# One-hot rows with a batch's columns innermost in a routed mixture-of-experts kernel

## What was changed

`hot_r` is laid out as (place, column) in place of (column, place), so that the batch's eight columns are innermost, and is made by one two-source comparison of 2048 elements per batch instead of eight comparisons with a per-partition scalar. `hot_c` and `hot_q` are laid out in groups of four columns, columns innermost; `hot_q` is made in two operations. `values` is transposed to match. The iotas hold their numbers repeated eight or four times; they are made later in POOL's order, behind the inverse RMS, with a semaphore of their own, and `iota_r` lies in a part of `w_lo` that is not yet in use. TensorE reads `hot_r` with a stride of 8 elements and `hot_q` with a stride of 4.

```diff
-        iota_r = sb("iota_r", [P, T], F16)
-        iota_c = sb("iota_c", [P, TILES], F16)
+        iota_c = sb("iota_c", [P, TILES, RUN], F16)
...
-        hot_c = take(BATCH * TILES).bitcast(F16).rearrange("p (r n c) -> p r n c", r=2, n=BATCH)
-        hot_r = take(BATCH * T).bitcast(F16).rearrange("p (r n c) -> p r n c", r=2, n=BATCH)
-        hot_q = take(3 * BATCH * TILES).bitcast(F16).rearrange("p (r n v c) -> p r n v c", r=2, n=BATCH, v=3)
+        hot_c = take(BATCH * TILES).bitcast(F16).rearrange("p (r g c n) -> p r g c n", r=2, n=RUN, c=TILES)
+        hot_r = take(BATCH * T).bitcast(F16).rearrange("p (r c n) -> p r c n", r=2, n=BATCH)
+        hot_q = take(3 * BATCH * TILES).bitcast(F16).rearrange("p (r g v c n) -> p r g v c n", r=2, n=RUN, v=3, c=TILES)
...
+        iota_r = w_lo[:, WE:WE + T * BATCH].rearrange("p (c n) -> p c n", n=BATCH)
...
-            pool.iota(iota_r[:, :], pattern=[[1, T]], base=0, channel_multiplier=0,
-                      allow_small_or_imprecise_dtypes=True).then_inc(s_const, 1)
-            pool.iota(iota_c[:, :], pattern=[[1, TILES]], base=0, channel_multiplier=0,
-                      allow_small_or_imprecise_dtypes=True).then_inc(s_const, 1)
...
             for c in range(4):
                 inverse_rms(c)
+            pool.iota(iota_r, pattern=[[1, T], [0, BATCH]], base=0, channel_multiplier=0,
+                      allow_small_or_imprecise_dtypes=True).then_inc(s_iota, 1)
+            pool.iota(iota_c[:, :, :], pattern=[[1, TILES], [0, RUN]], base=0, channel_multiplier=0,
+                      allow_small_or_imprecise_dtypes=True).then_inc(s_iota, 1)
             pool.wait_ge(s_norm, 1)
...
+            dve.wait_ge(s_iota, 2)
             for b in range(2 * J // BATCH):
                 ns = slice(b * BATCH, (b + 1) * BATCH)
                 if b >= 2:
                     dve.wait_ge(s_inv, b - 1)
-                for n in range(BATCH):
-                    at_n = b * BATCH + n
-                    dve.tensor_scalar(hot_r[:, b % 2, n, :], iota_r[:, :], row_f[:, at_n:at_n + 1], None, ALU.is_equal)
-                link(dve.tensor_tensor(hot_c[:, b % 2], iota_c[:, :].unsqueeze(1).to_broadcast([P, BATCH, TILES]),
-                                       tile16[:, ns].unsqueeze(2).to_broadcast([P, BATCH, TILES]), ALU.is_equal))
-                ins = dve.tensor_tensor(hot_q[:, b % 2],
-                                        hot_c[:, b % 2].unsqueeze(2).to_broadcast([P, BATCH, 3, TILES]),
-                                        values[:, ns, :].unsqueeze(3).to_broadcast([P, BATCH, 3, TILES]), ALU.mult)
+                dve.tensor_tensor(hot_r[:, b % 2], iota_r, row16[:, ns].unsqueeze(1).to_broadcast([P, T, BATCH]),
+                                  ALU.is_equal)
+                link(dve.tensor_tensor(hot_c[:, b % 2], iota_c[:, :, :].unsqueeze(1).to_broadcast([P, RUNS, TILES, RUN]),
+                                       tile16[:, ns].rearrange("p (g n) -> p g n", n=RUN).unsqueeze(2)
+                                       .to_broadcast([P, RUNS, TILES, RUN]), ALU.is_equal))
+                for g in range(RUNS):
+                    gs = slice(b * BATCH + g * RUN, b * BATCH + (g + 1) * RUN)
+                    ins = dve.tensor_tensor(hot_q[:, b % 2, g],
+                                            hot_c[:, b % 2, g].unsqueeze(1).to_broadcast([P, 3, TILES, RUN]),
+                                            values[:, :, gs].unsqueeze(2).to_broadcast([P, 3, TILES, RUN]), ALU.mult)
                 ins.then_inc(s_hot, 1)
...
-                        ins = nc.tensor.matmul(ps_slots[:, u, :], hot_r[:, b % 2, n, u * P:(u + 1) * P],
-                                               hot_q[:, b % 2, n].rearrange("p v c -> p (v c)"),
+                        ins = nc.tensor.matmul(ps_slots[:, u, :], hot_r[:, b % 2, u * P:(u + 1) * P, n],
+                                               hot_q[:, b % 2, n // RUN, :, :, n % RUN].rearrange("p v c -> p (v c)"),
```

More of the change, by code:

```diff
@@ L55 @@
 BATCH = 8
+RUN = 4
+RUNS = BATCH // RUN
 HALF = CHUNK // 2
@@ L136, in build_moe @@
         restart = sb("restart", [P, E * J], F32)
-        values = sb("values", [P, 2 * J, 3], F16)
+        values = sb("values", [P, 3, 2 * J], F16)
         rms_tmp = sb("rms_tmp", [P, J], F32)[:, :]
@@ L184, in build_moe @@
         code, pad, pos_f, wsum = (take(COLS).rearrange("p (u t) -> p u t", u=SUB) for _ in range(4))
-        tile16, row_f = take(J).bitcast(F16), take(2 * J)
+        tile16, row16 = (take(J).bitcast(F16) for _ in range(2))
+        take(J)
         pairs = area[:, at[0]:at[0] + 2 * E * J]
-        hot_c = take(BATCH * TILES).bitcast(F16).rearrange("p (r n c) -> p r n c", r=2, n=BATCH)
-        hot_r = take(BATCH * T).bitcast(F16).rearrange("p (r n c) -> p r n c", r=2, n=BATCH)
-        hot_q = take(3 * BATCH * TILES).bitcast(F16).rearrange("p (r n v c) -> p r n v c", r=2, n=BATCH, v=3)
+        hot_c = take(BATCH * TILES).bitcast(F16).rearrange("p (r g c n) -> p r g c n", r=2, n=RUN, c=TILES)
+        hot_r = take(BATCH * T).bitcast(F16).rearrange("p (r c n) -> p r c n", r=2, n=BATCH)
+        hot_q = take(3 * BATCH * TILES).bitcast(F16).rearrange("p (r g v c n) -> p r g v c n", r=2, n=RUN, v=3, c=TILES)
         assert at[0] <= J * H
@@ L237, in build_moe @@
         s_const = sem("s_const")
+        s_iota = sem("s_iota")
         s_cid = sem("s_cid")
@@ L552, in high_parts @@
                     ins.then_inc(s_whi, 1)
-            act.wait_ge(s_const, 8)
+            act.wait_ge(s_const, 6)
             act.wait_ge(s_ssq, J)
@@ L652, in _ @@
             link(dve.memset(ej(restart[:, :])[:, :, 0:1], 0.0))
-            dve.wait_ge(s_const, 8)
+            dve.wait_ge(s_const, 6)
             link(dve.tensor_scalar(tokv[P // 2:P, :], tokv[P // 2:P, :], 1.0, None, ALU.add))
             for k in range(2):
-                dve.tensor_copy(values[:, k * J:(k + 1) * J, 0], tokv[:, :])
+                dve.tensor_copy(values[:, 0, k * J:(k + 1) * J], tokv[:, :])
             def small_inputs():
@@ L763, in _ @@
             link(dve.tensor_scalar(slot_i, slot_i, T.bit_length() - 1, None, ALU.logical_shift_right))
-            dve.tensor_copy(row_f, part_i)
+            dve.tensor_copy(row16, part_i)
             link(dve.tensor_copy(tile16, slot_i))
@@ L770, in _ @@
             link(dve.tensor_tensor(wt[:, J:2 * J], ex[:, E * J:], wt[:, 0:J], ALU.mult))
-            link(dve.tensor_copy(values[:, :, 1], wt))
-            link(dve.tensor_copy(wt_h, values[:, :, 1]))
-            link(dve.tensor_tensor(values[:, :, 2], wt, wt_h, ALU.subtract))
+            link(dve.tensor_copy(values[:, 1, :], wt))
+            link(dve.tensor_copy(wt_h, values[:, 1, :]))
+            link(dve.tensor_tensor(values[:, 2, :], wt, wt_h, ALU.subtract))
+            dve.wait_ge(s_iota, 2)
             for b in range(2 * J // BATCH):
@@ L927, in _ @@
             weight_sums(0)
-            pe.wait_ge(s_const, 8)
+            pe.wait_ge(s_const, 6)
             pe.wait_ge(s_sel, 1)
```

## The computation

```python
xn = rms_w * (x * rsqrt(mean(x * x) + EPS))              # x: 4096 tokens x 256
gate = xn @ wg_W + wg_b + (genre_embed @ gg_W + gg_b)    # 8 experts
gate_w = softmax(gate)
topk_w, topk_i = top_k(gate_w, 2)
cw = sum(one_hot(topk_i, E) * topk_w[..., None], axis=-2)
h1 = relu(einsum('bsh,ehm->bsem', x, W1) + b1)           # 256 -> 512
h2 = relu(einsum('bsem,emn->bsen', h1, W2) + b2)         # 512 -> 512
out_e = einsum('bsen,enh->bseh', h2, W3) + b3            # 512 -> 256
return x + einsum('bseh,bse->bsh', out_e, cw)
```

## Where the time went without the edit

| | before |
|---|---|
| time, median of 3 runs | 546.1 us (544.77 to 546.47) |
| time of the profiled execution | 544.55 us |
| its span | 542.8 us |
| TensorE matmul busy | 474.0 us (87%) |
| VectorE busy | 328.0 us (60%) |
| ScalarE busy | 303.0 us (56%) |
| POOL busy | 293.4 us (54%) |
| mean granted TensorE clock | 0.924 of full speed |

### One profiled run, no edit

One profiled execution on the slowest core, in us unless ns is written; L12 is line 12 of the kernel. 1 busy time (PEld: TensorE's weight loads), 2 busy tenths in 40 slices (PEclk: granted clock), 3 DMA queues, 4 the chain that ended last, 5 costly groups with the idle time before them and its releaser, 6 DMA issues.

```text
span 542.8 us, 13907 instructions
## 1 busy us (share of the span) xinstructions
PE 474.0 (87%) x4284; PEld 419.1 (77%) x4285; DVE 328.0 (60%) x601; ACT 303.0 (56%) x616; POOL 293.4 (54%) x395
## 2 busy tenths in 40 slices
PE   7715617997999799999999999999999999999982
PEld 5505515886887698889888988898889888988871
DVE  5889937796887465556545654565456645664540
ACT  7879932766857454455445544554545454545430
POOL 3300075087878775666566555655565556655432
PEclk8955556998999999999999999999999999999996
DMA  8999154021232242231223222323232323333000
GB/s 318 423 421 395 76 184 126 3 40 21 59 103 40 42 68 48 40 51 40 52 39 49 44 50 44 48 38 58 39 48 40 58 39 48 49 52 42 1 1 0
DMA packets 19977, 45.30 MB, mean 83 GB/s; under 512 B 4972, under 2 KB 14254, under 8 KB 17774
## 3 DMA queue, kind: packets, MB, share of 16 engines
q0 software_dynamic: 14976, 18.64, 20.8%
q1 hardware_dynamic: 4896, 26.26, 12.5%
q10 hardware_dynamic: 77, 0.04, 0.1%
HBM read 36.52 MB, written 14.42 MB: 94 GB/s over the span
## 4 chain that ended last, share of the span: by engine, by line
PE 70%; POOL 12%; ACT 8%; issue 5%; DVE 3%; POOLq 1%; DMA 1%; ACTq 0%
PE bank L968 49%; PE bank L991 16%; POOL out L446 4%; ACT w_hi L531 3%; ACT w_hi L550 3%; PE bank L952 3%; POOL area L433 2%; PE bank L879 2%; POOL bound L391 1%; PE bank L890 1%; ACT unread_late L531 1%; ACT area L585 1%; POOL cto L428 1%; DVE area L824 1%; DMA area<-in_x,tab_from 1%
## 5 line engine op out<-in xcount | busy, mean ns | idle before, releaser
L968 PE MATMUL bank<-area,w_hi 128*128 128x256 f16 x1872 | 314.5, 276 | 12.0 <-DVE area L824 8.5
L968 PE MATMUL bank<-area,w_lo 128*128 128x256 f16 x936 | 257.7, 275 | 0.0
L585 ACT ACTIVATE area<-bank,cprm 128x256 f32<-128x256 f32 x312 | 158.4, 559 | 128.9 <-PE bank L968 117.2
L968 PEld LDWEIGHTS bank<-area,w_hi 128*128 x1872 | 184.0, 99 | 37.1 <-issue 14.3
L822 DVE CAST area<-area 128x512 f16<-128x512 f32 x156 | 70.8, 454 | 167.1 <-ACT area L585 166.6
L446 POOL DMA_INDIRECT out<-area,cto x78 | 127.7, 1637 | 47.7 <-issue 33.8
L991 PE MATMUL bank<-w_hi,area 128*128 x624 | 110.2, 275 | 3.7 <-DVE area L824 3.7
L824 DVE TENSOR_TENSOR area<-area 128x512 f16<-128x512 f32 x156 | 108.2, 694 | 5.4
L433 POOL DMA_INDIRECT area<-in_x,cfrom x72 | 79.1, 1099 | 42.6 <-POOL cfrom L428 31.6
L968 PEld LDWEIGHTS bank<-area,w_lo 128*128 x936 | 92.5, 99 | 11.7
L991 PE MATMUL bank<-w_lo,area 128*128 x312 | 85.8, 275 | 0.0
(11 more groups left out here) (156 smaller groups left out, 338.7 us busy)
## 6 DMA issues: line engine op xcount, KB each, us to landing
stage<-in_weights SPq DMA_DIRECT2D x7, 1024.0 KB, 5.5
w_lo<-in_weights SPq DMA_DIRECT2D x6, 1024.0 KB, 23.5
area<-in_x SPq DMA_DIRECT2D x8, 512.0 KB, 7.1
out<-in_x SPq DMA_DIRECT2D x8, 512.0 KB, 11.6
w_hi<-in_weights SPq DMA_DIRECT2D x3, 1024.0 KB, 26.5
out<-area,cto POOLq DMA_INDIRECT x78
area<-in_x,cfrom POOLq DMA_INDIRECT x72, 2.9
prm<-in_b SPq DMA_DIRECT2D x1, 1024.0 KB, 25.6
```

Of the source, the lines that this page charges most:

```text
L585: act.activation(to[:, m * T:(m + 1) * T], ps_h[layer][b][:, a * T:(a + 1) * T], ACT.Relu, bias=cprm[:, slot, 4 + 4 * layer + m:5 + 4 * la ...
L968: ins = nc.tensor.matmul(banks[m // 2][:, (m % 2) * T:(m % 2 + 1) * T], wp[:, bass.ds(w + at_w, P)], xp[:, cols], start=(k == 0 and n == 0 ...
```

## On the chip

The kernel needs nearly the same time, 0.47% less.

The changed kernel takes 542.84 us (median of 10 runs, 540.93 to 545.68), the kernel before 545.96 us in the same comparison (10 runs, 543.94 to 546.92): ratio 0.9953, 95% interval 0.9931 to 0.9976. The medians lie 3.12 us apart; the ratio with its interval puts the gain at 2.6 us, between 1.3 and 3.8 us.

A forecast was written before the change was run, and what follows sets the result against it. It took POOL's parameter arithmetic, slowed beside VectorE's low halves, to hold up the setup; clear of them, the end comes up to 3.3 us earlier. No full sum is given; forecast 543.4 us, 541.6 to 547.0 in 8 cases of 10.

The forecast's parts named there:

- The size of a batch: One-hot stage on VectorE in the setup: 1.21 + 0.31 + 2 x 0.39 us, with gaps 2.35 us, against 3.13 us before.
- The way in which it would have been slower: One-hot stage: two-source operations stay at 1.06 ns an element, a batch about 4.1 us, end at 554 us; slower 0.15.
- 6.2 us: One-hot stage in the setup: its eight batches on VectorE end this much earlier.
- the shorter stage alone buys nothing: Setup: ScalarE's squares end at 67.5 us and POOL's parameter arithmetic starts only behind them, at 68.5 us.
- The room left for TensorE's stride: One-hot matmuls, weight columns 16 bytes apart, unpriced: at 2.7 us a batch on TensorE some 2 us of gain left.
- The larger iota on POOL falls into its idle time.: Setup, POOL: the enlarged iota falls into POOL's idle time; no size given.
- the 3.3 us that the forecast took: POOL's four parameter operations, 4.5 us together, take 0.3 us each; first gathers and the end come up to 3.3 us earlier.
- its likeliest time: Whole kernel: 543.4 us; faster 0.58, within 0.3% 0.27, slower 0.15.

## Review

### Why the prediction was right, and where a step of it missed

The forecast was 543.4 us, between 541.6 and 547.0 us; measured were 542.84 us, ratio 0.9953 (0.9931 to 0.9976).

**The main cause.** The gain does not come from the shorter one-hot stage as such, but from what VectorE does after it: its low halves of the first weights, four operations with 1024 elements a partition, no longer run beside POOL's parameter arithmetic, and are over before POOL begins. The four POOL operations of five elements took 4.5 us beside the low halves and take 1.25 us without them, and from the start of the parameters to the first transposes it is 8.84 us in place of 12.05 us. With the one-hot stage kept short but the low halves put back beside the parameters, the gain went: 546.43 us, ratio 1.0018 (1.0001 to 1.0035). With the long one-hot stage of before but VectorE's first low halves taken out, it came: 541.43 us, ratio 0.9935 (0.9911 to 0.9958). The section "SBUF: two separate sides" of the Trainium skill's page "SBUF — State Buffer" says that VectorE and GpSimd share one pair of SBUF ports, which a VectorE operation with two SBUF inputs, if it starts first, holds for its whole length against a GpSimd operation that reads SBUF; here the low halves have two SBUF inputs, last 1.22 us each, and POOL's operations went through at one for each.

**The size of a batch held.** The forecast took 0.52 ns an element over a fixed 146 ns, from the operations of the old kernel that read at stride 1, and so 1.21, 0.31 and twice 0.39 us; measured were 1.22, 0.32 and twice 0.40 us. The way in which it would have been slower, two-source operations at 1.06 ns an element as with the broadcast innermost, did not come about. The stage starts at 41.80 us and its last VectorE operation ends at 59.84 us: 18.0 us against 25.1 us before (39.94 to 65.04), 7.1 us less where 6.2 us were forecast. The forecast added gaps to the four operations, 2.35 us a batch; they overlap at their ends instead, and where VectorE does not wait a batch follows the last after some 2.14 us.

**That the shorter stage alone buys nothing held.** With the low halves put back beside the parameters it gave no gain (546.43 us). ScalarE's squares still end last ahead of the parameters (69.6 us), and the token table, ready at 62.8 us, waits for POOL.

**The room left for TensorE's stride was enough.** No row priced it, and the forecast reckoned with up to 2.7 us a batch; 16 matmuls took 2.0 us in place of 1.75 us, both at a granted clock of 0.50 (1.2 GHz). VectorE waited for TensorE twice, 0.34 and 0.37 us, and this stayed off the path.

**The step that failed: "The larger iota on POOL falls into its idle time."** POOL was idle there, but VectorE was not free of it. The iota took 3.75 us, and VectorE's scalar operation of the Newton step of the inverse RMS, 0.18 us before, took 1.43 us, until the iota was over; ScalarE's scales, and with them POOL's parameters, come behind that step. With the iotas at the front a VectorE operation there took 3.61 us and the kernel 545.08 us. With the iotas behind the Newton step no VectorE operation was slowed and the parameters began 0.78 us earlier, but the time, 542.51 us, ratio 0.9948 (0.9930 to 0.9966), can't be told from the changed kernel's. So of the 3.3 us that the forecast took, the profile shows 3.2 us gained (12.05 to 8.84 us) and 1.25 us given back ahead of it; in another execution with the iotas at the same place it was 0.30 us, as the Newton step came later there. The measured 2.6 us (0.47% of 546 us; interval 1.3 to 3.8 us) lies between the net of 2.0 us and the full 3.2 us, and its interval holds both. The forecast had set its likeliest time 0.6 us above the full gain, but named no cause for it, so that it came within 0.6 us of the measured median is in part luck.

### What to carry to other kernels

When one engine's work is made shorter and is not on the path, ask what that engine does next, and beside whom: here the price lay in VectorE operations with two SBUF inputs running at the time at which POOL did short work on the path. POOL operations of five elements that take 1 us where their like take 0.2 us are the sign, here four of them. The cure that worked was to have the VectorE work over before POOL begins: moved only a little later, behind the parameters, it and the weight transfers that it sets free ran beside the gathers, and nothing was won (546.47 and 547.03 us). An operation placed in an engine's idle time is not free if another engine has to wait for it; look at what runs beside it.

### What the runs showed of the hardware that was not expected

- POOL's iota of 2048 f16 elements held up VectorE operations with one f32 SBUF input and a scalar for as long as it ran (0.18 us became 0.48, 1.43 and 3.61 us, each time to the iota's end), while VectorE's operations with two SBUF inputs and its reductions beside it took their usual 0.18 to 0.60 us. The same section of the Trainium skill's page "SBUF — State Buffer" has two SBUF inputs conflict only with a GpSimd operation that reads SBUF; an iota reads none, and the trace agrees.
- The iota with its numbers repeated eight times took 3.75 us for 2048 elements, 1.8 ns an element; the flat one of before took 0.35 us for 256, at most 1.4 ns an element.
- One stretch of 72 matmuls behind a wait took 8.03 us in one execution and 9.70 us in another, with mean granted clocks of 1.00 and 0.66 in the five microseconds around its start; the waits were 3.19 and 3.20 us. Steps of that size can hide a gain of 0.5% in a comparison of two profiles.
